# A two-layer graph network on one core: the order of the first loads, of the turned blocks behind Wk, and of the high parts beside Wq

## The chip, the cores and the metric

The kernel runs on one core of one Trainium2 chip. The metric is the time of one execution on the device in microseconds; a kernel's time is the median of several executions. The profile is of one further execution.

## The reference, cut to what matters

A layer has three parts: a graph convolution, a linear attention ("mix") and a mixture of experts, all on 625 nodes of 1024 features. The change lies in the first stages of the first layer:

```python
xn = _layernorm(x, axis=-1)                       # x is (625, 1024)
x = x + _L0_gnn_ref(xn, W, edge_weight, src, dst) + _L0_mix_ref(xn[None], Wq, Wk, Wv, proj)[0]
...
def _L0_mix_ref(x, Wq, Wk, Wv, proj):             # proj is (1024, 256)
    q, k, v = x @ Wq.T, x @ Wk.T, x @ Wv.T
    q_prime = elu(q @ proj) + 1
    k_prime = elu(k @ proj) + 1
    num = q_prime @ (k_prime.T @ v)
    return num / (q_prime.sum(-1, keepdims=True) + 1e-8)
...
def _L0_gnn_ref(x, W, edge_w, src, dst):          # 10625 edges
    return segment_sum((x @ W)[src] * edge_w[:, None], dst)
```

Later stages (16 experts and a shared one, the relational convolution of the second layer, its attention and its experts) follow in the same program.

## The kernel before

Every engine runs a program written out by hand as a list of calls (`t_...` for TensorE, `a_...` for ScalarE, `v_...` for VectorE, `p_...` for POOL, `sync` for SP, which issues nearly all loads). They are tied by semaphores: `q.wait_ge(signal, key)` waits until the step called key was signalled. Engines, and each queue of transfers, work in the order written.

Products are made in three parts, since each operand is split into a high and a low part: ScalarE copies a loaded chunk of weights to its high part (`a_high`), VectorE subtracts that from the chunk for the low part (`v_low`; for chunks `proj 1` and `Wk1` POOL does it), and TensorE then makes high x high, high x low and low x high (`mm3`, L199). A call of `a_high(q, key)` or `v_low(q, key)` does all chunks up to the one behind key, as there are two slots for the parts (`ws0`, `ws1`); a slot comes free when the products of the chunk before it have ended. The eight chunks of `Wk` each have a place of their own for the loaded data (`wk0` to `wk7`), those of `proj`, `Wq` and what follows share three (`wr0` to `wr2`), and a load into one of these waits for the low part of the chunk that lay there.

The order of the first stages:

- SP (`sync`) issues the indices, `cst` (128 columns of a unit matrix, `ident`, then 628 of a running index, `iota`), edge weights, `bcol`, `tri`, then the chunks in the order of use: proj, Wk, Wq, W0, WvT and so on. The five blocks of `x` (125 rows each; `shares` cuts each into loads of 112 and 13 rows) stand between chunks of Wk. POOL fills two scratch tensors with -1 (`scr_wedges`, `scr_edges`) from the tile `none`.
- VectorE sorts the edges by block of their source (`v_features`, from `v_buckets` to `v_index`), which gives `widx`; then POOL scatters the edges with 85 indirect transfers (`p_sort`) and reads them back as `se`. The first sum over edges, in the adjacency stage, uses `se`; `scr_edges` is written by a second scatter much later. Five small operations work out `off`, where the buckets begin, for the adjacency stage.
- TensorE makes `g` = Wk.T proj out of the chunks `Wk0` to `Wk7` (`t_feature`, 24 products per chunk, into four banks of PSUM that `ps.held` keeps).
- VectorE takes the statistics of each block of `x` (`v_stats`, L839; `v_aggregate`) between the low parts of Wk3, Wk4 and Wk5; `v_layernorm` then works out scale and shift for all blocks at once, ScalarE normalizes each block (`a_normalize`, L1175), TensorE turns it (`t_turn_norm`, L1157, 8 transposes into two banks), and ScalarE and VectorE take its high and low parts from the banks (`a_turned_norm`, L1191, and the loop in `v_layernorm`). There are four banks for turned blocks, so the third block waits until the first one's are emptied. Between them the quarters of `g` are kept in the same two parts (`a_keep`, `v_keep`).
- The mix stage (`t_mix0`) waits for the last quarter of `g`, makes xn g for the five blocks (`kf`), then `gq` = Wq.T proj out of eight chunks of Wq. Beside Wq, ScalarE and VectorE make elu + 1 of the five blocks of `kf` (`elu_pieces`: minimum, exponential, sum, high and low part). From `xk` on TensorE works through the rest of the mix, W0 and WvT, then comes the adjacency stage.

Of the kernel before, what the change touches and what calls it, by code (L numbers as in the profile page):

```python
# [3 lines left out]
ALU = mybir.AluOpType  # L4
# [10 lines left out]
N, D, T, TP = 625, 1024, 5, 125  # L15
# [4 lines left out]
NG, GC = 32, 3  # L20
# [219 lines left out]
class Program:  # L240
# [414 lines left out]
    def sync(self, e):  # L655
        q = Line(e, self.counting)
        a, m = self.a, self.m
        blocks = self.blocks()
        for i, n in enumerate(("src", "dst", "edge_type_8")):
            e.dma_start(m["ei"][0:TP, i * EC:(i + 1) * EC], a[n].rearrange("(p c) -> p c", p=TP)).then_inc(*self.landed(n).up(0))  # L660
        e.dma_start(m["cst"], a["cst"]).then_inc(*self.landed("cst").up(0))
        e.dma_start(m["w"][0:TP, :], a["edge_weight"].rearrange("(p c) -> p c", p=TP)).then_inc(*self.landed("edge_weight").up(0))
        e.dma_start(m["bcol"], a["bcol"]).then_inc(*self.landed("bcol").up(0))
        e.dma_start(m["tri"], a["tri"]).then_inc(*self.landed("tri").up(0))
        for c in self.W.all:
            for t in {("Wk", 2): (0, 1), ("Wk", 3): (2,), ("Wk", 4): (3,), ("Wk", 5): (4,)}.get(c.key, ()):
                for i, j in shares(TP):
                    e.dma_start(rows(self.x, T)[i:j, t, :], a["x"][t * TP + i:t * TP + j, :]).then_inc(*self.landed(f"x{t}").up(0))
            n = self.W.of[c.key] - self.W.of["root", 0, 0] - 4
            if 0 <= n < 24:  # L670
                self.s_store_tallies(q, self.tallies(blocks[n][2]))
            if c.raw_over:
                q.wait_ge(*self.low(c.raw_over.key))
            elif c.region == 1 and c.raw in ("er0", "er1"):
                q.wait_ge(self.s("x_plus_xn"), T - 1)
                q.wait_ge(self.landed("placed"), 2 * T - 1)
            elif c.region == 1:
                q.wait_ge(self.s("product"), self.last0)
                q.wait_ge(*self.low(self.last0))
            elif c.region == 2:  # L680
                q.wait_ge(*self.low(self.last1))
            dst = c.at.rearrange("p (k c) -> p k c", k=c.src.shape[1]) if len(c.src.shape) == 3 else c.at
            e.dma_start(dst, c.src).then_inc(*self.landed(c.raw).up(c.key))
        ov = self.out.rearrange("(t p) d -> p t d", p=TP)
        q.wait_ge(*self.ps.done(("w2", 0), T - 1))
        for i, j in shares(TP):
            e.dma_start(ov[i:j, :, 0:512], rows(self.x, T)[i:j, :, 0:512]).then_inc(*self.landed("out0").up(0))
        for t in range(T):
            q.wait_ge(*self.ps.done(("w2", 1), t))
            for i, j in shares(TP):  # L690
                e.dma_start(ov[i:j, t, 512:1024], rows(self.x, T)[i:j, t, 512:1024]).then_inc(*self.landed("out1").up(0))
        for h in range(2):
            q.wait_ge(self.landed(f"out{h}"), 0)
        e.nop()
# [154 lines left out]
    def t_features(self, q):  # L849
        self.t_count(q, "weighted", T, self.m["wssc"])  # L850
        self.ps.held = set(self.ps.take("Wk", 4))
        for o in range(KD):
            for t in {6: (0, 1), 7: (2, 3)}.get(o, ()):
                self.t_turn_norm(q, 0, t)
            self.t_feature(q, "Wk", o)
        self.t_turn_norm(q, 0, T - 1)
        self.ps.held = set()

    def t_feature(self, q, n, o):
# [26 lines left out]
    def t_chunk_ends(self, q):  # L886
        e, m, ps = q.e, self.m, self.ps
        b, = ps.take("chunks", 1)
        for emptied in ps.before("chunks"):
            q.wait_ge(*emptied)  # L890
        q.wait_ge(self.landed("cst"), 0)
        q.wait_ge(self.s("sorted"), "chunk ends")
        mm(e, ps.one(b, 128, 0, NCH + 1), m["ones"][0:NCH, :], m["dg"][0:NCH, :], True, True).then_inc(*self.s("sort_sums").up("chunks"))

# [12 lines left out]
    def a_features(self, q):  # L907
# [10 lines left out]
        for t in range(2, 4):  # L918
            self.a_normalize(q, 0, t)
        self.a_high(q, ("Wk", KD - 2))  # L920
        for t in range(2):
            self.a_turned_norm(q, 0, t)
        self.a_normalize(q, 0, T - 1)
        self.a_keep(q, "Wk", "g", range(2))
        for t in range(2, 4):
            self.a_turned_norm(q, 0, t)
        self.a_keep(q, "Wk", "g", range(2, 3))
        self.a_turned_norm(q, 0, T - 1)
        self.a_keep(q, "Wk", "g", range(3, 4))
        for t in range(T):  # L930
            self.a_norm(q, 0, t)

    def v_features(self, q):
# [33 lines left out]
        self.v_positions(q, "weighted", T, bk)  # L967
        self.v_index(q, bk, w_, NW, m["widx"], "widx")
        self.v_low(q, ("Wk", 1))
        off, at = m["off"][0:1, :], m["o2"][0:1, 0:NG]  # L970
        ts(e, at, self.iota[0:1, 0:NG], end[0:1, 0:1], None, ALU.is_ge).then_inc(*S.up())
        for b in range(1, T - 1):
            q.wait_ge(S)
            stt(e, at, self.iota[0:1, 0:NG], end[0:1, b:b + 1], at, ALU.is_ge, ALU.add).then_inc(*S.up())
        q.wait_ge(S)
        ts(e, off, at, float(NT), None, ALU.mult).then_inc(*S.up("off"))
        for t in range(T):
            q.wait_ge(self.landed(f"x{t}"), 0)
            for c in range(2):
# [3 lines left out]
                self.v_low(q, ("Wk", t + 1))  # L983
        self.xd = self.s("stats"), self.stats_at
        self.v_layernorm(q, 0)

    def v_buckets(self, q, nb, bucket, soh):

# [115 lines left out]
    def p_sort(self, q):  # L1104
# [1 line left out]
        q.wait_ge(self.s("sorted"), "none")  # L1106
        wedges = self.d_wedges.rearrange("(p c) f -> p (c f)", p=128)
        e.dma_start(wedges, m["none"][:, 0:NW * 4]).then_inc(*self.landed("no_edges").up(0))
        e.dma_start(self.d_edges.rearrange("(p c) f -> p (c f)", p=128), m["none"]).then_inc(*self.landed("no_edges").up(1))
        self.p_low(q, ("proj", 1))  # L1110
        self.p_low(q, ("Wk", 1))
        q.wait_ge(self.s("sorted"), "widx")
        q.wait_ge(self.s("sorted"), "dat")
        q.wait_ge(self.landed("no_edges"), 1)
        for c in range(EC):
            to = bass.IndirectOffsetOnAxis(ap=m["widx"][0:TP, c:c + 1].bitcast(U32), axis=0)
            e.indirect_dma_start(self.d_wedges, to, m["dat"][0:TP, 4 * c:4 * c + 4], None).then_inc(*self.landed("weighted_edges").up(c))
        q.wait_ge(self.landed("weighted_edges"), EC - 1)
        e.dma_start(m["se"], wedges).then_inc(*self.landed("sorted_edges").up(0))

    def p_scatter(self, q, part):
# [71 lines left out]
    def v_layernorm(self, q, L):  # L1193
# [41 lines left out]
        for t in range(T):  # L1235
            if t + 2 < T and not keep:
                norm(t + 2)
            if keep and t in (2, 4):
                self.v_keep(q, "Wk", "g", range(t - 2, t // 2 + 1))
            for j in range(2):  # L1240
                key = ("ln", L, t)
                src = ps.one(ps.group[key][j], 128, 0, 4 * TP).rearrange("p (k n) -> p k n", k=4)
# [1 line left out]
                q.wait_ge(*ps.done(key, j, "high"))  # L1244
                lo_of(e, Tl[c], src, Th[c]).then_inc(*ps.out(key, j, "low"))
        if keep:
            self.v_keep(q, "Wk", "g", range(3, 4))
            for t in range(T):
                norm_low(t)

# [111 lines left out]
    def a_mix0(self, q):  # L1362
# [1 line left out]
        pieces = self.elu_pieces()  # L1364
        self.a_high(q, ("Wq", 0))
        for o in range(KD):
            if o < T:
                self.a_elu_exp(q, pieces[o])
            self.a_high(q, ("Wq", o))
            if o < T:  # L1370
                self.a_elu_high(q, pieces[o])
        self.a_keep(q, "Wq", "gq")
        for k in range(KD):
            q.wait_ge(self.s("mix0_sums"), ("xk", k))
# [1668 lines left out]
```

## Time and profile before

| | |
|---|---|
| median of 3 runs | 2825.14 us (2825.01 to 2826.19) |
| the profiled execution, its own time | 2818.34 us |
| its span, from the first instruction to the last | 2816.5 us |
| mean granted clock of TensorE | 0.986 |
| TensorE products busy | 2679.4 us (95%) |
| VectorE busy | 1730.0 us (61%) |
| ScalarE busy | 1289.3 us (46%) |
| POOL busy | 536.3 us (19%) |

A share of busy time is a mean over stages. The chain that ended last follows back from the last instruction what released each step; the timeline lists one engine's instructions with the idle time ahead of each and what ended it. In the windows, PEclk is the clock granted to TensorE as a share of 2.4 GHz, and the DMA share is the mean over 16 engines.

### The profile page before, as it was taken

To read this page: it belongs to the slowest core of one execution; us is meant where nothing else is said; L and a number is where in the kernel's file an instruction comes from. 1 tells how busy PE (TensorE), PEld (TensorE's weight loads), DVE (VectorE), ACT (ScalarE), POOL (GpSimd) and SP (SyncE) were. 2 spreads that over 40 slices of the span, in tenths; PEclk is the share of its full clock that TensorE was granted. 3 is DMA by queue.
4 is the path that set the end of the run, shared out by engine and by line. 5 is a ranking of instruction groups with operands and counts; after the bars stand their busy time and mean duration, and the time that the engine had idled before them with its cause. 6 is when DMAs were issued, how large, how long until landed. Compare 5 with 4: busy or idle time off the path is not lost.

```text
span 2816.5 us, 35121 instructions
## 1 busy us (share of the span) xinstructions
PE 2679.4 (95%) x13835; PEld 2181.4 (77%) x13835; DVE 1730.0 (61%) x2059; ACT 1289.3 (46%) x1667; POOL 536.3 (19%) x504
## 2 busy tenths in 40 slices
PE   6999898999999999999989998999999999999999
PEld 6878787777767776766789997666788888788788
DVE  7479545788777887788655656887333333335353
ACT  4227223667666766677356666664111112112121
POOL 6759024422220000000110000443200000003100
PEclk9999999999999999999999999999999999999999
DMA  6233036999999999999721111555221122121222
GB/s 165 63 109 96 16 105 221 325 324 331 322 324 327 336 324 322 338 348 334 231 75 46 38 39 46 159 162 168 90 64 60 57 72 71 60 82 45 75 65 74
DMA packets 162910, 458.31 MB, mean 163 GB/s; under 512 B 26073, under 2 KB 54489, under 8 KB 162746
## 3 DMA queue, kind: packets, MB, share of 16 engines
q1 hardware_dynamic: 127834, 409.11, 42.6%
q0 software_dynamic: 20416, 33.77, 4.8%
q10 hardware_dynamic: 14496, 13.17, 1.4%
q8 instruction: 111, 1.82, 0.3%
q14 instruction: 53, 0.43, 0.1%
HBM read 412.13 MB, written 43.65 MB: 162 GB/s over the span
## 4 chain that ended last, share of the span: by engine, by line
PE 80%; DVE 9%; DMA 6%; ACT 3%; issue 2%; SPq 0%; DVEq 0%; POOL 0%; ACTq 0%; POOLq 0%
PE ps L199 78%; DMA er<-in_wd 4%; DVE es_l L224 2%; ACT es_h L705 2%; DVE od L216 1%; DMA yg<-scr_eo,sgi 1%; DVE Aw L212 1%; PE ps L1157 1%; DVE ws_l L224 1%; PE ps L1896 0%; DMA er<-in_wg 0%; ACT ws_h L705 0%; DVE x L212 0%; DMA wk<-in_Wk 0%; DVE zq_h L2384 0%
## 5 line engine op out<-in xcount | busy, mean ns | idle before, releaser
L224 DVE TENSOR_TENSOR es_l<-er,es_h 128x1408 fp32r<-128x1408 f32 (+1 forms) x455 | 653.8, 1445 | 190.2 <-ACT es_h L705 184.5
L705 ACT ACTIVATE es_h<-er 128x1408 fp32r<-128x1408 f32 (+1 forms) x455 | 563.6, 1242 | 256.5 <-PE ps L199 178.2
L705 ACT ACTIVATE ws_h<-wr 128x1024 fp32r<-128x1024 f32 x170 | 178.8, 1054 | 674.1 <-PE ps L199 673.7
L224 DVE TENSOR_TENSOR ws_l<-wr,ws_h 128x1024 fp32r<-128x1024 f32 x168 | 209.5, 1248 | 345.8 <-ACT ws_h L705 345.5
L199 PE MATMUL ps<-ws_h,T_h 128*125 128x512 f32 x880 | 356.6, 405 | 0.0
L199 PE MATMUL ps<-ws_h,T_l 128*125 128x512 f32 x880 | 348.0, 395 | 0.0
L199 PE MATMUL ps<-ws_l,T_h 128*125 128x512 f32 x880 | 347.9, 395 | 0.0
L199 PE MATMUL ps<-es_h,xe_h 128*98 128x512 f32 (+1 forms) x768 | 208.6, 380 | 12.9 <-DVE es_l L224 9.9
L199 PE MATMUL ps<-es_h,xe_l 128*98 128x512 f32 (+1 forms) x768 | 205.2, 375 | 0.0
L199 PE MATMUL ps<-es_l,xe_h 128*98 128x512 f32 (+1 forms) x768 | 205.2, 375 | 0.0
L199 PEld LDWEIGHTS ps<-ws_h,T_l 128*125 128x125 f32 x880 | 163.5, 186 | 41.8
L199 PEld LDWEIGHTS ps<-ws_h,T_h 128*125 128x125 f32 x880 | 163.8, 186 | 41.1 <-DVE ws_l L224 0.8
L199 PEld LDWEIGHTS ps<-ws_l,T_h 128*125 128x125 f32 x880 | 163.3, 186 | 37.7
L199 PEld LDWEIGHTS ps<-es_h,xe_h 128*98 128x98 f32 x768 | 119.8, 163 | 59.8 <-DVE es_l L224 17.6
L199 PEld LDWEIGHTS ps<-es_l,xe_h 128*98 128x98 f32 x768 | 125.4, 163 | 38.4
L199 PEld LDWEIGHTS ps<-es_h,xe_l 128*98 128x98 f32 x768 | 125.3, 163 | 38.4
L199 PE MATMUL ps<-T_h,ws_h 128*128 128x314 f32 x656 | 152.7, 310 | 1.0 <-DVE ws_l L224 0.7
L199 PE MATMUL ps<-T_l,ws_h 128*128 128x314 f32 x656 | 150.5, 307 | 0.0
L199 PE MATMUL ps<-T_h,ws_l 128*128 128x314 f32 x640 | 146.2, 307 | 0.0
L220 DVE SCALAR_TENSOR_TENSOR acc<-acc,same,ps 128x314 int16<-128x314 int16 x244 | 120.9, 537 | 33.8 <-PE ps L199 28.5
L220 DVE SCALAR_TENSOR_TENSOR ua<-ps,m,ua 125x512 f32<-125x512 f32 x80 | 60.0, 750 | 126.0 <-PE ps L199 126.0
L199 PE MATMUL ps<-es_h,heT_h 128*98 128x512 f32 x352 | 117.0, 414 | 17.3 <-DVE es_l L224 13.5
(449 smaller groups left out, 5273.8 us busy)
## 6 DMA issues: line engine op xcount, KB each, us to landing
er<-in_wg SPq DMA_DIRECT2D x128, 704.0 KB
er<-in_wu SPq DMA_DIRECT2D x128, 704.0 KB
er<-in_wd SPq DMA_DIRECT2D x176, 512.0 KB
wr<-in_rel SPq DMA_DIRECT2D x64, 512.0 KB
scr_adj<-acc SPq DMA_DIRECT2D x123, 157.0 KB, 2.5
wr<-in_Wqkv SPq DMA_DIRECT2D x24, 512.0 KB
wr<-in_gate SPq DMA_DIRECT2D x16, 512.0 KB
wr<-in_w SPq DMA_DIRECT2D x13, 512.0 KB
```

Of the source, the lines that this page charges most:

```text
L199: return e.matmul(out, l, r, start=start, stop=stop, skip_group_check=True)
L212: return e.tensor_tensor(out, x, y, op)
L216: return e.tensor_scalar(out, x, s1, s2, op0) if op1 is None else e.tensor_scalar(out, x, s1, s2, op0, op1)
L220: return e.scalar_tensor_tensor(out=out, in0=x, scalar=s, in1=y, op0=op0, op1=op1)
L224: return e.tensor_tensor(lo, src, hi.bitcast(F32), ALU.subtract)
L705: q.e.activation(c.hi, c.at, ACT.Copy).then_inc(*self.s("high").up(c.key))
L1157: ins = e.transpose(ps.one(bs[k // 4], 128, (k % 4) * TP, TP), buf[t][:, k * 128:(k + 1) * 128], self.ident[0:TP, 0:TP])
```

## The change

In the first loads, only columns 128 to 176 of `cst` are loaded at the start; the other columns follow ahead of Wk6 under the signal `cst_all`, for which TensorE waits ahead of the first turned block. Block 2 of `x` is issued ahead of Wk2, block 3 ahead of Wk3, block 4 ahead of Wk4. POOL issues the filling of `scr_edges` as its scatter comes to edge column 30, and waits for it ahead of the read-back. On VectorE the five operations for `off` move behind the first layernorm.

Of the turned blocks, block 0 is turned ahead of Wk6's products, blocks 1 and 2 ahead of Wk7's, blocks 3 and 4 behind them (before: 0 and 1, then 2 and 3, then 4). ScalarE and VectorE keep three quarters of `g` behind block 2 and the last one between blocks 3 and 4.

Beside Wq, ScalarE makes the high part of the next chunk ahead of the exponential of the block, and not behind it.

```diff
--- before.py
+++ after.py
@@ -658,12 +658,15 @@
         blocks = self.blocks()
         for i, n in enumerate(("src", "dst", "edge_type_8")):
             e.dma_start(m["ei"][0:TP, i * EC:(i + 1) * EC], a[n].rearrange("(p c) -> p c", p=TP)).then_inc(*self.landed(n).up(0))
-        e.dma_start(m["cst"], a["cst"]).then_inc(*self.landed("cst").up(0))
+        e.dma_start(m["cst"][:, 128:176], a["cst"][:, 128:176]).then_inc(*self.landed("cst").up(0))
         e.dma_start(m["w"][0:TP, :], a["edge_weight"].rearrange("(p c) -> p c", p=TP)).then_inc(*self.landed("edge_weight").up(0))
         e.dma_start(m["bcol"], a["bcol"]).then_inc(*self.landed("bcol").up(0))
         e.dma_start(m["tri"], a["tri"]).then_inc(*self.landed("tri").up(0))
         for c in self.W.all:
-            for t in {("Wk", 2): (0, 1), ("Wk", 3): (2,), ("Wk", 4): (3,), ("Wk", 5): (4,)}.get(c.key, ()):
+            if c.key == ("Wk", 6):
+                for i, j in ((0, 128), (176, 128 + NT)):
+                    e.dma_start(m["cst"][:, i:j], a["cst"][:, i:j]).then_inc(*self.landed("cst_all").up(0))
+            for t in {("Wk", 2): (0, 1, 2), ("Wk", 3): (3,), ("Wk", 4): (4,)}.get(c.key, ()):
                 for i, j in shares(TP):
                     e.dma_start(rows(self.x, T)[i:j, t, :], a["x"][t * TP + i:t * TP + j, :]).then_inc(*self.landed(f"x{t}").up(0))
             n = self.W.of[c.key] - self.W.of["root", 0, 0] - 4
@@ -850,10 +853,12 @@
         self.t_count(q, "weighted", T, self.m["wssc"])
         self.ps.held = set(self.ps.take("Wk", 4))
         for o in range(KD):
-            for t in {6: (0, 1), 7: (2, 3)}.get(o, ()):
+            for t in {6: (0,), 7: (1, 2)}.get(o, ()):
+                q.wait_ge(self.landed("cst_all"), 0)
                 self.t_turn_norm(q, 0, t)
             self.t_feature(q, "Wk", o)
-        self.t_turn_norm(q, 0, T - 1)
+        for t in range(3, T):
+            self.t_turn_norm(q, 0, t)
         self.ps.held = set()
 
     def t_feature(self, q, n, o):
@@ -888,7 +893,7 @@
         b, = ps.take("chunks", 1)
         for emptied in ps.before("chunks"):
             q.wait_ge(*emptied)
-        q.wait_ge(self.landed("cst"), 0)
+        q.wait_ge(self.landed("cst_all"), 0)
         q.wait_ge(self.s("sorted"), "chunk ends")
         mm(e, ps.one(b, 128, 0, NCH + 1), m["ones"][0:NCH, :], m["dg"][0:NCH, :], True, True).then_inc(*self.s("sort_sums").up("chunks"))
 
@@ -918,15 +923,14 @@
         for t in range(2, 4):
             self.a_normalize(q, 0, t)
         self.a_high(q, ("Wk", KD - 2))
-        for t in range(2):
+        self.a_turned_norm(q, 0, 0)
+        self.a_normalize(q, 0, T - 1)
+        for t in range(1, 3):
             self.a_turned_norm(q, 0, t)
-        self.a_normalize(q, 0, T - 1)
-        self.a_keep(q, "Wk", "g", range(2))
-        for t in range(2, 4):
-            self.a_turned_norm(q, 0, t)
-        self.a_keep(q, "Wk", "g", range(2, 3))
+        self.a_keep(q, "Wk", "g", range(3))
+        self.a_turned_norm(q, 0, 3)
+        self.a_keep(q, "Wk", "g", range(3, 4))
         self.a_turned_norm(q, 0, T - 1)
-        self.a_keep(q, "Wk", "g", range(3, 4))
         for t in range(T):
             self.a_norm(q, 0, t)
 
@@ -967,13 +971,6 @@
         self.v_positions(q, "weighted", T, bk)
         self.v_index(q, bk, w_, NW, m["widx"], "widx")
         self.v_low(q, ("Wk", 1))
-        off, at = m["off"][0:1, :], m["o2"][0:1, 0:NG]
-        ts(e, at, self.iota[0:1, 0:NG], end[0:1, 0:1], None, ALU.is_ge).then_inc(*S.up())
-        for b in range(1, T - 1):
-            q.wait_ge(S)
-            stt(e, at, self.iota[0:1, 0:NG], end[0:1, b:b + 1], at, ALU.is_ge, ALU.add).then_inc(*S.up())
-        q.wait_ge(S)
-        ts(e, off, at, float(NT), None, ALU.mult).then_inc(*S.up("off"))
         for t in range(T):
             q.wait_ge(self.landed(f"x{t}"), 0)
             for c in range(2):
@@ -983,6 +980,13 @@
                 self.v_low(q, ("Wk", t + 1))
         self.xd = self.s("stats"), self.stats_at
         self.v_layernorm(q, 0)
+        off, at = m["off"][0:1, :], m["o2"][0:1, 0:NG]
+        ts(e, at, self.iota[0:1, 0:NG], end[0:1, 0:1], None, ALU.is_ge).then_inc(*S.up())
+        for b in range(1, T - 1):
+            q.wait_ge(S)
+            stt(e, at, self.iota[0:1, 0:NG], end[0:1, b:b + 1], at, ALU.is_ge, ALU.add).then_inc(*S.up())
+        q.wait_ge(S)
+        ts(e, off, at, float(NT), None, ALU.mult).then_inc(*S.up("off"))
 
     def v_buckets(self, q, nb, bucket, soh):
 
@@ -1106,16 +1110,18 @@
         q.wait_ge(self.s("sorted"), "none")
         wedges = self.d_wedges.rearrange("(p c) f -> p (c f)", p=128)
         e.dma_start(wedges, m["none"][:, 0:NW * 4]).then_inc(*self.landed("no_edges").up(0))
-        e.dma_start(self.d_edges.rearrange("(p c) f -> p (c f)", p=128), m["none"]).then_inc(*self.landed("no_edges").up(1))
         self.p_low(q, ("proj", 1))
         self.p_low(q, ("Wk", 1))
         q.wait_ge(self.s("sorted"), "widx")
         q.wait_ge(self.s("sorted"), "dat")
-        q.wait_ge(self.landed("no_edges"), 1)
+        q.wait_ge(self.landed("no_edges"), 0)
         for c in range(EC):
+            if c == 30:
+                e.dma_start(self.d_edges.rearrange("(p c) f -> p (c f)", p=128), m["none"]).then_inc(*self.landed("no_edges").up(1))
             to = bass.IndirectOffsetOnAxis(ap=m["widx"][0:TP, c:c + 1].bitcast(U32), axis=0)
             e.indirect_dma_start(self.d_wedges, to, m["dat"][0:TP, 4 * c:4 * c + 4], None).then_inc(*self.landed("weighted_edges").up(c))
         q.wait_ge(self.landed("weighted_edges"), EC - 1)
+        q.wait_ge(self.landed("no_edges"), 1)
         e.dma_start(m["se"], wedges).then_inc(*self.landed("sorted_edges").up(0))
 
     def p_scatter(self, q, part):
@@ -1235,8 +1241,8 @@
         for t in range(T):
             if t + 2 < T and not keep:
                 norm(t + 2)
-            if keep and t in (2, 4):
-                self.v_keep(q, "Wk", "g", range(t - 2, t // 2 + 1))
+            if keep and t > 2:
+                self.v_keep(q, "Wk", "g", (range(3), range(3, 4))[t - 3])
             for j in range(2):
                 key = ("ln", L, t)
                 src = ps.one(ps.group[key][j], 128, 0, 4 * TP).rearrange("p (k n) -> p k n", k=4)
@@ -1244,7 +1250,6 @@
                 q.wait_ge(*ps.done(key, j, "high"))
                 lo_of(e, Tl[c], src, Th[c]).then_inc(*ps.out(key, j, "low"))
         if keep:
-            self.v_keep(q, "Wk", "g", range(3, 4))
             for t in range(T):
                 norm_low(t)
 
@@ -1364,11 +1369,9 @@
         pieces = self.elu_pieces()
         self.a_high(q, ("Wq", 0))
         for o in range(KD):
-            if o < T:
-                self.a_elu_exp(q, pieces[o])
             self.a_high(q, ("Wq", o))
             if o < T:
-                self.a_elu_high(q, pieces[o])
+                self.a_elu(q, pieces[o])
         self.a_keep(q, "Wq", "gq")
         for k in range(KD):
             q.wait_ge(self.s("mix0_sums"), ("xk", k))
```

## Rows read from the trace of the kernel before

**Rows 1.** The page's chain that ended last, by engine
```profile
PE 80%; DVE 9%; DMA 6%; ACT 3%; issue 2%; SPq 0%; DVEq 0%; POOL 0%; ACTq 0%; POOLq 0%
```

**Rows 2.** The same chain in order of time (start us, us, what)
```profile
48.94 1.04 PE ps L1157 x8
...
51.15 2.87 PE ps L199 x24
...
57.46 18.90 PE ps L199 x144
...
92.12 44.03 PE ps L199 x318
```

**Rows 3.** Timeline of ScalarE, Wk chunks (start, us, instruction, [idle before <-releaser])
```profile
25.34 1.06 ACT L705 ACTIVATE ws_h<-wk 128x1024 fp32r<-128x1024 f32 x1 [3.23 <-DMA wk<-in_Wk]
...
29.74 1.06 ACT L705 ACTIVATE ws_h<-wk 128x1024 fp32r<-128x1024 f32 x1 [3.34 <-DMA wk<-in_Wk]
...
34.36 1.06 ACT L705 ACTIVATE ws_h<-wk 128x1024 fp32r<-128x1024 f32 x1 [3.56 <-DMA wk<-in_Wk]
...
42.11 1.04 ACT L705 ACTIVATE ws_h<-wk 128x1024 fp32r<-128x1024 f32 x1
```

**Rows 4.** Timeline of TensorE: three products behind a wait
```profile
29.72 0.39 PE L199 MATMUL ps<-proj_h,ws_h 128*128 128x256 f32 x1 [1.94 <-DVE ws_l L224]
...
57.46 0.39 PE L199 MATMUL ps<-g_h,T_h 128*125 128x256 f32 x1 [2.58 <-DVE g_l L224]
...
87.69 0.39 PE L199 MATMUL ps<-proj_h,ws_h 128*128 128x256 f32 x1 [1.29 <-DVE ws_l L224]
```

**Rows 5.** Timelines of POOL and VectorE: the sorted edges' issue and first use
```profile
174.25 0.61 POOL L1119 DMA_DIRECT2D se<-scr_wedges  x1 [1.55 <-DMA scr_wedges<-dat,widx]
...
208.21 0.23 DVE L1462 CAST sw_h<-se 128x96 fp32r<-128x96 f32 x1
```

**Rows 6.** DMA queues, 0 to 4 us, then 4 to 8: packets, MB, share
```profile
q1 hardware_dynamic: 368, 0.17, 35.2%
...
q0 software_dynamic: 123, 0.43, 26.2%
```

**Rows 7.** Windows: busy us per engine, granted clock (PEclk), DMA share, GB/s
```profile
core 0: us, PE busy (x) PEld busy (x) DVE busy (x) ACT busy (x) POOL busy (x), PEclk, DMA share, GB/s
...
10.00:12.00 2.00, 0.00 (x0) 0.00 (x0) 1.23 (x1) 1.71 (x2) 0.00 (x0) 1.00 1.03 422
...
20.00:22.00 2.00, 2.00 (x16) 2.00 (x16) 1.93 (x3) 0.95 (x1) 0.00 (x0) 1.00 0.99 209
...
32.00:34.00 2.00, 2.00 (x11) 2.00 (x11) 1.59 (x4) 0.00 (x0) 1.70 (x2) 0.50 1.05 343
...
58.00:60.00 2.00, 2.00 (x12) 2.00 (x11) 2.00 (x3) 2.00 (x3) 1.73 (x1) 0.55 0.06 2
...
60.00:62.00 2.00, 2.00 (x13) 2.00 (x12) 2.00 (x2) 2.00 (x3) 1.97 (x1) 0.59 0.07 2
...
84.00:88.00 4.00, 2.71 (x22) 2.50 (x22) 2.41 (x4) 1.37 (x2) 2.73 (x3) 1.00 0.53 135
```

**Rows 8.** Timeline of VectorE before the first layernorm
```profile
24.76 0.79 DVE L220 SCALAR_TENSOR_TENSOR o<-cst,lg,o 1x32 f32<-1x32 f32 x3
...
38.15 0.17 DVE L216 TENSOR_SCALAR r<-mv 125x5 f32<-125x5 f32 x1
```

**Rows 9.** Timelines of ScalarE and VectorE, one round beside Wq
```profile
85.01 0.42 ACT L1355 ACTIVATE hx<-hx 125x256 f32<-125x256 f32 x1 [1.02 <-DVE hx L216]
...
85.33 1.04 ACT L705 ACTIVATE ws_h<-wr 128x1024 fp32r<-128x1024 f32 x1
...
88.00 0.42 ACT L1360 ACTIVATE kf_h<-hx 125x256 fp32r<-125x256 f32 x1 [1.63 <-DVE hx L220]
...
86.41 1.23 DVE L224 TENSOR_TENSOR ws_l<-wr,ws_h 128x1024 fp32r<-128x1024 f32 x1 [1.43 <-ACT ws_h L705]
...
87.55 0.42 DVE L220 SCALAR_TENSOR_TENSOR hx<-ps,hx 125x256 f32<-125x256 f32 x1
```

## The prediction, made before the changed kernel was run

> **What bounds the kernel now.** I read the chain that ended last first: TensorE is 80% of it, VectorE 9%, a transfer 6% [rows 1]. Most of the chain is products back to back, and the change touches none of those. So I read the chain again in order of time for the first 140 us, to see where products wait [rows 2]. Three stretches there are not TensorE. Until the chunk `Wk5` (chunk o of `Wk`) has landed, the chain is loads: ScalarE's high part of Wk3, Wk4 and Wk5 each starts the moment its chunk lands, at 25.34, 29.74 and 34.36 us [rows 3]. Next comes normalizing, turning and splitting the blocks, until the first product with `g` at 57.46. The third is the stage of Wq, where TensorE stands still three times, for 1.29 us in the row shown (1.15 and 1.30 in the other two) [rows 4], until 92.12, from where it runs for 44.03 us without a stop [rows 2].
>
> From 92 us on I looked for anything that is tied to the clock on the wall and not to TensorE. I found one candidate, the scatter of the weighted edges on POOL: its read-back `se` is issued at 174.25 and first used at 208.21 [rows 5]. It has more than 25 us to spare after landing. The expert weights wait for products, so their stream moves with them. What is gained before 92 us should therefore reach the end whole.
>
> **Part 1, less ahead of the first weights.** Ahead of proj and Wk, 378 KB of `cst` become a slice of 24 KB, and the 246 KB filling of `scr_edges` moves behind thirty scatters. Price of the filling: from 4 to 8 us the software queue moved the 0.43 MB of both fillings and took 26.2% of the engines for it, which is 1.05 us of all sixteen; `scr_edges` is 0.25 MB of that (128 rows of 492 floats), so 0.6 us [rows 6]. Price of `cst`: 128 rows of 756 floats, 0.39 MB, at the 422 GB/s that proj reaches are 0.92 us [rows 7]. The slice still has 128 rows. The 368 small packets of the first 4 us took 35.2% of sixteen engines, 61 ns each, so 128 cost 0.49 us and the saving is 0.43 us [rows 6]. I take 0.6 + 0.43, about 1.05 us. The bounds are 0.4 us (the filling hides in gaps of the other queue) and 1.45 us (all 0.61 MB at 422 GB/s, the slice free).
> On the slice, the Trainium skill ("DMA: Bandwidth & Descriptors", Specifications) says that rows under 512 B do not reach the line rate. The 61 ns packets agree; by bytes alone the slice would cost 0.06 us and the sum would be 0.43 us better.
>
> The other pieces of `cst` now go ahead of Wk6. That costs their own 0.9 us plus some, but ScalarE takes Wk6 only after two blocks are normalized, at 42.11 [rows 3], so they hide in some 5 us; without that cover they would cost 1 us.
>
> **Part 2, x sooner.** Block 2 passes Wk2, block 3 Wk3, block 4 Wk4; all of x still passes Wk5. While x flows the engines are full at 209 GB/s, half the 422 of weights alone [rows 7]. One chunk and one block take 4.40 and 4.62 us (the steps of rows 3), so a block is about 2.2 us. Wk2, Wk3 and Wk4 land 2.2 us later by order and 1.05 earlier by part 1: about 22.1, 26.4 and 30.8. Wk5 has the same bytes ahead as before, less part 1: 33.3. VectorE's order is the low part of Wk5, then the statistics of block 4, then the variance at 38.15 [rows 8]. So the variance moves with Wk5, by 1.05 us, and x sooner adds nothing of its own. The five small `off` operations leave VectorE; three of them take 0.79 us [rows 8], so all five some 1.3. They free 1.3 us where it will wait for later chunks, and cost 1.3 us behind the last `norm_low`, beside products of `g` that run 14 us longer: nothing either way. On SP the two new issues stand ahead of Wk6 and what follows; Wk5 and x are issued before them.
>
> **Part 3, blocks turned.** Today blocks 2 and 3 are turned between Wk6 and Wk7: the first at 48.94, when block 0's banks come free, and Wk7's products start at 51.15 [rows 2]. That is two blocks of 1.04 us. Afterwards block 1 is turned in the wait before 48.94, only block 2 lies between, and Wk7 starts at once after it: 1.15 us sooner. Behind Wk7 two blocks follow instead of one, but the keep of `g`'s last quarter, for which the product with `g` waits, now stands ahead of the last block on both ScalarE and VectorE. So one turn, two copies, two subtractions and one keep remain, as today: 54.02 to 57.46, 3.44 us [rows 2, 4]. The last block's turn hides under the copies. I take 1.15 us, bounds 0 (TensorE waits for block 1's banks before the third turn) and 1.3.
>
> **The clock beside part 3.** Today TensorE waits 2.58 us before 57.46, and then the granted clock is 0.55 and 0.59 for the four microseconds from 58 to 62 [rows 4, 7]; at 1.2 instead of 2.4 GHz for part of it, that loses 2 x 0.45 + 2 x 0.41 = 1.7 us. Afterwards a turned block fills a microsecond of that wait and 1.5 us are left. After a wait of 1.94 us (before 29.72) the clock fell too, to 0.50 [rows 4, 7]; through the three waits of Wq it stayed at 1.00 [rows 7]. 1.5 is nearer to 1.29 than to 1.94, so I take that the clock holds and 1.7 us come back; the bounds are 0 and 1.7.
>
> **Part 4, beside Wq.** Per chunk ScalarE does exponential, high part of the next chunk, high part of the ELU; VectorE does minimum, low part, sum, ELU's low part. Today the exponential (85.01) waits for the minimum, the high part follows at 85.33, the low part at 86.41, the sum at 87.55, ELU's high part at 88.00, its low part and the next minimum behind that, and the round is 4.43 us [rows 4, 9] (87.69 to 92.12 at TensorE). Products of a chunk take 2.87 us [rows 2], so 1.55 us are lost per round, ramp included. Afterwards the high part goes first. The round closes from high part to low part (1.08), to sum (1.14), to ELU's high part (0.45), to the next high part (0.33, as 85.01 to 85.33): 3.0 us [rows 9]. VectorE's low part of the ELU and its minimum (0.46 each) now run beside the high part. The first round moves too, since the high part of Wq3 may start when Wq1's products have ended and its slot is free. Worked through chunk by chunk on the old clock, Wq5's products start at 87.93 instead of 92.12: 4.2 us. Bounds: 3.0 (each round 0.4 longer) and 4.3 (no wait left). The loads keep up: the chunk asked for when Wq3's low part ends, near 83.2, has moved by 88 (0.53 of 4 us busy, 135 GB/s [rows 7]), under 4.8 us, and its high part would come some 6.8 us after the asking.
>
> **Sum.** 1.05 + 1.15 + 1.7 + 4.2 = 8.1 us off the profiled execution: its span of 2816.5 becomes 2808.4, its own time of 2818.3 becomes 2810.2. The median of the runs shown, 2825.14, lies 6.8 us above that own time; I take the difference along: 2817.0.
>
> **Rivals.**
> *The clock gives nothing back.* The 1.5 us wait still lowers it, or the waits of 1.5 to 1.65 us that I work out ahead of Wk2, Wk3 and Wk4 lower it earlier. For: 1.94 us was enough [rows 4, 7]. Gain 6.4 us, 2818.7. The Trainium skill ("TensorE: Matmul & The Clock Gate", A second HAM failure mode) has short idles between groups make the clock swing; by that rule this rival would be the likelier, while Wq's stage with its waits at clock 1.00 speaks against it.
> *The loads move nothing.* x's slow packets make Wk5 no earlier, or the fillings were hidden anyway. For: the engines are full at half rate. Then parts 3 and 4 with half the clock remain, 6.2 us: 2818.9.
> *Wq's round finds another bound* (late chunk, slot not free): parts 1 to 3 only, 3.9 us, 2821.2. Against: the loads' slack above.
> *Slower.* Later Wk2 to Wk4 starve TensorE until the clock falls to its lower level and stays there from Wk3 to Wk7. Five chunks then take up to 2.87 us more each, 14.4 us; waits that I work out in that stretch (1.5 before Wk4, 2.6 around blocks 0 and 1, 0.4 before block 2) take up 4.5. The 9.9 left stand against parts 1, 3, 4 (6.4): 3.5 us slower, 2828.6. It decides against the change from four slow chunks on, and passes 0.2% only if some of the products with `g` are slow too. Against: today a fall lasts under 4 us each time [rows 7].
>
> **How the numbers follow.** Forecast 45%, no clock 28%, loads nothing 12%, Wq bound elsewhere 7%, slower 4%, anything else 4%. The time is the forecast's, 2817.0. The range's lower end is every upper bound together, 8.75 us, one fall of the clock less in some later stage, 1.7 us, and the 1.2 us by which the three runs differ: 2813.5. Its upper end takes in the fourth case with the same 1.2 us, 2822.4. Outside lie the slower case, the odd rest and the edges of the others, not over two tenths. 0.2% is 5.65 us, about what a measurement here can tell from no change: 2819.5 is the border. Under it lie nine tenths of the forecast, two thirds of the second case and two fifths of the third: 0.65. Slower by as much: 0.03. The rest: 0.32.
>
> **What would show it.** Wk5's high part near 33.3; Wk7's products near 49.0; first product with `g` near 55.2, clock 1.00 behind it; rounds of 3.0 us in Wq; the long run of TensorE from about 84. It is wrong if Wk5 lands as late as today, if the clock sits near 0.5 for several slices before 50 us, or if later stages (adjacency, experts) do not start sooner by what Wq's end shows.

## The result, and the profile after

The changed kernel took 2808.24 us in the median of seven executions (2803.42 to 2822.72), the kernel before 2822.55 beside it (seven, 2820.02 to 2826.19): ratio 0.9953, 95% interval 0.9936 to 0.9970. So it is faster, by 0.5%: 13.3 us by the ratio, 14.3 by the medians, 12.4 by the means. The time lies 5.3 us under the low end of the predicted range. The profiled execution, with a span of 2820.9 us, is the slowest of the seven; it tells where the order of the work changed, and not what the change is worth.

The chain by engine has hardly moved [rows 1]:
```profile
PE 78%; DVE 10%; DMA 6%; ACT 3%; issue 3%; another core or an unknown queue 0%; SPq 0%; POOL 0%; DVEq 0%; ACTq 0%
```
ScalarE's timeline of the changed kernel, the high parts of Wk2 to Wk5 and the first normalized block:
```profile
22.92 1.06 ACT L708 ACTIVATE ws_h<-wk 128x1024 fp32r<-128x1024 f32 x1 [6.83 <-DMA wk<-in_Wk]
26.87 1.06 ACT L708 ACTIVATE ws_h<-wk 128x1024 fp32r<-128x1024 f32 x1 [2.89 <-DMA wk<-in_Wk]
30.13 1.06 ACT L708 ACTIVATE ws_h<-wk 128x1024 fp32r<-128x1024 f32 x1 [2.21 <-DMA wk<-in_Wk]
32.80 1.06 ACT L708 ACTIVATE ws_h<-wk 128x1024 fp32r<-128x1024 f32 x1 [1.61 <-PE ps L199]
...
38.37 2.37 ACT L1181 ACTIVATE lnx<-x,shift,nrm 125x1024 f32<-125x1024 f32 x2 [1.36 <-DVE nrm L212]
```
Wk3 starts later than before (26.87 against 25.34), Wk5 1.56 us sooner [rows 3]. TensorE's timeline, three products behind a wait:
```profile
42.99 0.58 PE L199 MATMUL ps<-proj_h,ws_h 128*128 128x256 f32 x1 [2.20 <-DVE ws_l L224]
...
57.35 0.39 PE L199 MATMUL ps<-g_h,T_h 128*125 128x256 f32 x1 [2.27 <-ACT g_h L904]
...
87.61 0.39 PE L199 MATMUL ps<-proj_h,ws_h 128*128 128x256 f32 x1 [1.30 <-DVE ws_l L224]
```
The first, ahead of Wk6's products, was about half as long in the kernel before, where block 1 was turned in it:
```profile
44.46 0.39 PE L199 MATMUL ps<-proj_h,ws_h 128*128 128x256 f32 x1 [1.07 <-DVE ws_l L224]
```
In the windows of the changed kernel the granted clock falls to its lower level (1.2 GHz) in that wait, and is at the upper one (2.4 GHz) where it was 0.55 before [rows 7]:
```profile
42.00:44.00 2.00, 1.01 (x4) 1.01 (x5) 0.94 (x1) 2.00 (x3) 1.69 (x2) 0.54 0.07 2
44.00:46.00 2.00, 2.00 (x12) 2.00 (x11) 1.07 (x1) 2.00 (x4) 1.39 (x2) 0.50 0.06 2
46.00:48.00 2.00, 2.00 (x11) 2.00 (x11) 1.37 (x5) 0.96 (x1) 1.70 (x2) 0.50 0.12 3
48.00:50.00 2.00, 2.00 (x16) 2.00 (x15) 0.00 (x0) 0.32 (x1) 1.70 (x2) 0.76 0.07 2
...
58.00:60.00 2.00, 2.00 (x19) 2.00 (x18) 2.00 (x3) 2.00 (x3) 1.70 (x2) 1.00 0.13 3
```
Beside Wq, ScalarE's timeline has the high part, then the exponential, then the ELU's high part; the round is 2.99 us (77.83 to 80.82), until the high part of Wq5 has to wait ("remote": the profile's rows do not name what ended that wait):
```profile
77.83 1.04 ACT L708 ACTIVATE ws_h<-wr 128x1024 fp32r<-128x1024 f32 x1
78.94 0.42 ACT L1360 ACTIVATE hx<-hx 125x256 f32<-125x256 f32 x1
80.50 0.42 ACT L1365 ACTIVATE kf_h<-hx 125x256 fp32r<-125x256 f32 x1 [1.14 <-issue]
80.82 1.04 ACT L708 ACTIVATE ws_h<-wr 128x1024 fp32r<-128x1024 f32 x1
...
85.24 1.06 ACT L708 ACTIVATE ws_h<-wr 128x1024 fp32r<-128x1024 f32 x1 [1.33 <-remote]
```

### The profile page after: what moved, and what is told of

Its sections match the earlier page's. It is cut to its first block, busy times and chain, and to the rows that moved or that the text cites. A ratio compares the mean times of both kernels' runs of the same rounds, so it can differ in the third digit from the quotient of the medians.

```text
span 2820.9 us, 35125 instructions
## 1 busy us (share of the span) xinstructions
PE 2676.9 (95%) x13835; PEld 2178.2 (77%) x13835; DVE 1727.9 (61%) x2059; ACT 1289.3 (46%) x1667; POOL 535.0 (19%) x504
## 4 chain that ended last, share of the span: by engine, by line
PE 78%; DVE 10%; DMA 6%; ACT 3%; issue 3%; another core or an unknown queue 0%; SPq 0%; POOL 0%; DVEq 0%; ACTq 0%
PE ps L199 76%; DMA er<-in_wd 4%; DVE es_l L224 2%; ACT es_h L708 2%; DVE od L216 1%; DMA er<-in_wg 1%; DVE Aw L212 1%; DVE ws_l L224 1%; DVE x L212 1%; PE ps L1899 0%; DMA wk<-in_Wk 0%; DMA yg<-scr_eo,sgi 0%; PE ps L1163 0%; DVE T_l L224 0%
```

## The experiments

One span scatters too much to compare, so each trace is cut at five marks. A is the time to the start of the first normalized block (the loads); B runs from there to the first product with `g` (the turned blocks); C on to ScalarE's high part of Wq2 (the products with `g`); D on to its copies of `gq` (the rest of the stage of Wq); E on to the first cast of `se` in the adjacency stage. All in us, one trace per row:

| kernel | A | B | C | D | E |
|---|---|---|---|---|---|
| before | 39.83 | 17.63 | 18.99 | 24.71 | 107.05 |
| before, again | 38.03 | 17.63 | 19.05 | 24.71 | 113.83 |
| x sooner alone | 39.83 | 17.63 | 17.44 | 24.71 | 112.78 |
| cst and filling alone | 36.55 | 17.63 | 18.98 | 25.94 | 112.70 |
| all the loads | 35.48 | 17.63 | 18.73 | 25.95 | 113.58 |
| turned blocks alone | 39.56 | 18.29 | 17.44 | 24.72 | 114.08 |
| Wq alone | 38.84 | 17.63 | 19.04 | 21.15 | 113.61 |
| changed | 38.37 | 18.98 | 17.46 | 22.60 | 110.55 |
| changed, again | 35.12 | 17.53 | 18.99 | 22.72 | 113.26 |
| changed, third | 35.66 | 17.50 | 18.98 | 21.38 | 115.63 |
| 0, 1 ahead of Wk6 | 37.97 | 16.46 | 17.46 | 22.45 | 108.04 |
| the same, again | 35.09 | 16.46 | 17.43 | 21.53 | 115.91 |
| the same, filling at column 70 | 36.65 | 16.46 | 17.47 | 21.89 | 113.24 |
| the same, W0 sooner | 38.21 | 16.46 | 17.47 | 21.05 | 107.46 |

**The changed kernel again** (no edit).


> The changed kernel once more, to size the gain. By the sum of the prediction it is 8.1 us under the kernel before (ratio 0.9971); by the first result it is 13.3 us under it (0.9953). In the trace the long run of TensorE should begin near 84 us where the clock holds between Wk5 and Wk7, and near 87 us where it falls there.


2815.32 us, ratio 0.9972 [0.9956, 0.9988], twelve executions. The difference of the means is 7.7 us, where the first seven gave 12.4. ScalarE waits in the stage of Wq in this trace too, for Wq6 and Wq7.

**Wq alone.**
```diff
-                self.a_elu_exp(q, pieces[o])
             self.a_high(q, ("Wq", o))
             if o < T:
-                self.a_elu_high(q, pieces[o])
+                self.a_elu(q, pieces[o])
```


> Only the order beside Wq is changed. Prediction: 4.2 us less (ratio 0.9985), rounds of 3.0 us. Rival, that the excess over the forecast sits beside or behind Wq: 8 to 9 us less (0.997). If a later wait takes the gain back: no difference.


2820.11 us, 0.9992 [0.9978, 1.0005]. D falls by 3.56 us. Its rounds on ScalarE's timeline are some 3.0 us to the end, without the wait above:
```profile
82.27 1.05 ACT L705 ACTIVATE ws_h<-wr 128x1024 fp32r<-128x1024 f32 x1
...
85.26 1.04 ACT L705 ACTIVATE ws_h<-wr 128x1024 fp32r<-128x1024 f32 x1
```

**All the loads** (`cst`, filling, x, `off`).
```diff
-        e.dma_start(m["cst"], a["cst"]).then_inc(*self.landed("cst").up(0))
+        e.dma_start(m["cst"][:, 128:176], a["cst"][:, 128:176]).then_inc(*self.landed("cst").up(0))
...
-            for t in {("Wk", 2): (0, 1), ("Wk", 3): (2,), ("Wk", 4): (3,), ("Wk", 5): (4,)}.get(c.key, ()):
+            for t in {("Wk", 2): (0, 1, 2), ("Wk", 3): (3,), ("Wk", 4): (4,)}.get(c.key, ()):
...
+            if c == 30:
+                e.dma_start(self.d_edges.rearrange("(p c) f -> p (c f)", p=128), m["none"]).then_inc(*self.landed("no_edges").up(1))
```


> Only the first loads are changed (most of cst and the filling later, x sooner, the off operations later). Prediction: 1.05 us less (0.9996), the variance at 37.1 us. Rival, that the excess sits in the loads: 5 to 6 us less (0.998).


2820.78 us, 0.9991 [0.9976, 1.0006]. A is 4.35 us shorter than in the first trace of before, not 1.05. D is 1.24 us longer, here and with `cst` and the filling alone: TensorE's signals that the products of the last two chunks are done come 3.77 us apart (3.76 in the other trace), where 24 products take 2.87.

**Turned blocks alone** (with the order of ScalarE and VectorE that belongs to it).
```diff
-            for t in {6: (0, 1), 7: (2, 3)}.get(o, ()):
+            for t in {6: (0,), 7: (1, 2)}.get(o, ()):
...
```


> Only the order of the turned blocks and of the kept quarters of g is changed. Prediction: 1.15 us less, 2.85 with the clock that comes back (0.9996 to 0.9990). Rival, that the excess sits here: 6 us less (0.998).


2821.78 us, 0.9989 [0.9970, 1.0007]. B is 0.66 us longer. TensorE's timeline and a window show the wait and the clock of the changed kernel again:
```profile
44.19 0.58 PE L199 MATMUL ps<-proj_h,ws_h 128*128 128x256 f32 x1 [2.26 <-DVE ws_l L224]
```
```profile
44.00:46.00 2.00, 1.81 (x8) 1.81 (x9) 0.14 (x1) 2.00 (x4) 1.70 (x2) 0.50 0.12 3
```
None of the three parts alone can be told from no change; their means give 2.0 (loads), 2.4 (turned blocks) and 2.8 us (Wq), together 7.2, each plus or minus 2.8 to 3.3.

**The kernel before again** (no edit).


> The kernel before, unchanged, timed against itself and profiled a second time. Theory A (an execution of this kernel scatters by several us, and three runs or one profile say less than the prediction took): ratio 1.000 with an interval of about 0.0013 to either side, single times spread over 15 us or more, and the second trace differs from the first behind 100 us: from the first xk product to the first adjacency product some 114 to 117 us, as in all five traces of changed kernels, instead of the 110.3 us of the first trace. Theory B (the change itself lengthens the stage from xk to the adjacency, which gives back some 4 to 6 us of what is gained before it): the stage takes 110 to 111 us again.


2823.10 us over twelve, against 2824.14 over 21 beside it: 1.0002 [0.9985, 1.0019]; single times from 2815.65 to 2833.94. E is 6.8 us longer than in the first trace. Two things make it: copies of `xk` on ScalarE come every 2.25 us, while TensorE's rows go on at their pace of some 1.77 us per group, and then TensorE's rows stand still ahead of W0's second chunk and the clock falls:
```profile
105.72 0.38 ACT L1375 ACTIVATE xk_h<-ps 128x256 fp32r<-128x256 f32 x1 [1.85 <-PE ps L199]
107.97 0.38 ACT L1375 ACTIVATE xk_h<-ps 128x256 fp32r<-128x256 f32 x1 [1.86 <-remote]
```
```profile
138.97 0.79 PE L199 MATMUL ps<-ws_h,T_h 128*125 128x512 f32 x1 [4.50 <-DVE ws_l L224]
```
```profile
140.00:142.00 2.00, 2.00 (x6) 1.61 (x5) 2.00 (x1) 0.00 (x0) 1.73 (x1) 0.50 0.88 242
```
Not all of the 4.50 us need be idleness: the products whose rows end at 134.47 are signalled only at 137.26. This stretch is long in the changed kernel too, but it is nothing that the change gives back: the first trace of before was a lucky one.

**x sooner alone** and **`cst` and filling alone**: the two halves of the loads. The first has the line of x from the diff above, and `off` moved; the second has the rest.


> The kernel before with x issued sooner and the five off operations moved, and nothing else. Theory of the prediction: the first normalized block stays where it was, 39.8 us, within 0.5. Rival (x sooner lets weights and slow rows of x flow side by side, which is where the loads' 4.5 us come from): the high part of Wk5 starts near 31 instead of 34.36 us, the first normalized block near 36.5.

> The kernel before with the narrow first load of cst and the later filling, x as before. Theory of the prediction: Wk5's high part 1.05 us sooner, 33.3, the first normalized block at 38.8. Rival (x sooner carries the gain): no more than 1 us. Second rival (the bytes ahead of the weights cost more than at full rate): 3 us or more, the first normalized block at 36.8 or sooner.


2819.82 and 2821.22 us, one execution each. With x sooner A stays at 39.83 although Wk5 starts at 33.53; with `cst` and the filling Wk5 starts at 31.08 and A is 36.55. The first is no sign that Wk5 does not matter: x sooner made Wk4 2.09 us later (31.83), and VectorE then has no idle time from Wk4's low part at 32.92 to the variance at 38.15, so Wk4 sets the variance in place of Wk5. TensorE waited 2.38 us ahead of Wk2's products there, and the clock fell at 25.97. ScalarE's high part of Wk5 in the one and in the other:
```profile
33.53 1.06 ACT L705 ACTIVATE ws_h<-wk 128x1024 fp32r<-128x1024 f32 x1 [0.64 <-DMA wk<-in_Wk]
```
```profile
31.08 1.06 ACT L708 ACTIVATE ws_h<-wk 128x1024 fp32r<-128x1024 f32 x1 [4.03 <-PE ps L199]
```
The trace with x sooner also has TensorE's wait ahead of the first product with `g` [rows 4] nearly to the hundredth, 2.57 us, with the clock at its upper level behind it; C is 1.54 us shorter, with nothing changed in that stretch:
```profile
57.46 0.38 PE L199 MATMUL ps<-g_h,T_h 128*125 128x256 f32 x1 [2.57 <-DVE g_l L224]
```
```profile
58.00:60.00 2.00, 2.00 (x19) 2.00 (x18) 2.00 (x3) 2.00 (x3) 1.73 (x1) 1.00 0.07 2
```

**Blocks 0 and 1 ahead of Wk6** in the changed kernel, twice, beside **the changed kernel a third time**.
```diff
-            for t in {6: (0,), 7: (1, 2)}.get(o, ()):
+            for t in {6: (0, 1), 7: (2,)}.get(o, ()):
```


> The changed kernel with one line put back in part: blocks 0 and 1 are turned ahead of Wk6, block 2 ahead of Wk7, blocks 3 and 4 behind. Theory A (the second turned block ahead of Wk6 is what kept TensorE's clock up there): the wait ahead of Wk6's products is about 1.1 us instead of 2.2, the granted clock stays at 1.00 through Wk6 and Wk7 instead of 0.50 to 0.54, Wk7's products start some 1.5 to 2.5 us sooner behind the first normalized block than in the changed kernel, and the time is 1 to 2.5 us under the changed kernel's, a ratio near 0.996. Theory B (the wait sits elsewhere, since the third turn needs block 0's banks): the wait and the fall of the clock move behind Wk6, ahead of block 2, and the time is that of the changed kernel, 0.9966.

> Blocks 0 and 1 ahead of Wk6, block 2 ahead of Wk7, blocks 3 and 4 behind, a second time, now beside the changed kernel. If the clock ahead of Wk6 is worth what the traces say (18.98, 17.53 and 18.29 us from the first normalized block to the first product with g against 16.46), it is 1 to 2.5 us under the changed kernel of this call in the median, the stretch is 16.46 us again and the granted clock 1.00 from 28 to 66 us. If the first comparison was chance, the two are within 1 us of each other, and the clock falls somewhere.

> The changed kernel once more, beside the versions with block 1 turned ahead of Wk6. If its time scatters about one mean, the ratio to the kernel before lies between 0.9953 and 0.9972, that is 7.5 to 12.5 us, and the trace shows again a wait of 2.2 us ahead of Wk6's products with the granted clock near 0.5 behind it, 17.5 to 19.0 us from the first normalized block to the first product with g.


2812.65 us, 0.9956 [0.9942, 0.9971], then 2812.49, 0.9965 [0.9947, 0.9983]; the changed kernel beside the second one 2814.95, 0.9973 [0.9958, 0.9988]. Whether this version is faster than the changed kernel the times leave open (means 2.7 us apart, plus or minus 3.9). The stages are clear: B is 16.46 us in all four traces of this order, against 17.50 to 18.98, and the granted clock is 1.00 from 28 to 66 us in each. TensorE's waits and a window of the first of them:
```profile
42.60 0.39 PE L199 MATMUL ps<-proj_h,ws_h 128*128 128x256 f32 x1 [1.07 <-DVE ws_l L224]
...
54.43 0.39 PE L199 MATMUL ps<-g_h,T_h 128*125 128x256 f32 x1 [1.73 <-DVE g_l L224]
```
```profile
44.00:46.00 2.00, 1.74 (x15) 1.53 (x13) 1.46 (x4) 2.00 (x4) 1.70 (x2) 1.00 0.13 3
```
In the second and third traces of the changed kernel the clock fell at both places, ahead of Wk6 and behind a wait of 2.02 and 2.10 us ahead of the first product with `g`; the third:
```profile
54.00:56.00 2.00, 2.00 (x12) 2.00 (x11) 2.00 (x3) 2.00 (x4) 1.70 (x2) 0.50 0.13 3
```

**The filling at column 70** of that version.
```diff
-            if c == 30:
+            if c == 70:
```


> The version with block 1 ahead of Wk6, in which the filling of scr_edges is issued at edge column 70 instead of 30, so that it leaves the stage of Wq (near 145 us instead of 73). Theory A (the filling delays Wq's late chunks): ScalarE no longer waits 1.3 and 2.0 us for Wq6 and Wq7, and from the high part of Wq2 to the copies of gq it is 21.2 us, as with the Wq part alone, instead of 22.45 to 22.7. Theory B (the three places for loaded chunks are too few at rounds of 3.0 us, since a chunk lands some 8 us after it is asked for): the waits stay, 22.4 to 22.7.


2812.08 us, one execution. The filling now starts at 142.06 us, D is 21.89, and ScalarE still waits, for Wq7:
```profile
86.93 1.06 ACT L708 ACTIVATE ws_h<-wr 128x1024 fp32r<-128x1024 f32 x1 [3.31 <-remote]
```
Neither theory is right, since no load is late. A high part waits for two things: its chunk, and a free slot, that is, the products of the chunk two before it. The packets and semaphores of the changed kernel's first trace give (us):

| high part of | load issued | chunk moved | products two before: rows end | signalled | high part starts |
|---|---|---|---|---|---|
| Wq5 | 77.16 | 80.27 | 83.35 | 85.16 | 85.24 |
| Wq6 | 80.16 | 83.52 | 86.31 | 88.90 | 88.98 |

The view of the DMA queues from 78 to 80.5 us has the whole of Wq5 (0.52 MB):
```profile
q1 hardware_dynamic: 144, 0.52, 71.2%
```
It is the same for every such wait of Wq5 to Wq7 in the first two traces of the changed kernel and in the two of this order that have one: each start follows a signal of TensorE by 0.08 or 0.09 us, and the chunk had landed 2.4 us before or more. In the trace here Wq7 had landed at 84.05, and the signal came at 86.84.

**W0's second chunk sooner** in that version.
```diff
+        self.a_high(q, ("W0", 0, 0))
         for piece in pieces[T:]:
             self.a_elu(q, piece)
...
+        self.v_low(q, ("W0", 0, 0))
         for piece in pieces[T:]:
             self.v_elu(q, piece)
```


> The version with block 1 ahead of Wk6, in which ScalarE and VectorE make the parts of W0's second chunk ahead of the pieces of qf instead of behind them. Theory A (TensorE's wait of 1.5 to 4.5 us ahead of that chunk, and the fall of the clock behind it in four traces, come from the order on ScalarE): the wait is gone, the clock stays at 1.00 from 130 to 150 us, and the time is 2 to 5 us under that of the version without it, a ratio near 0.995 or below. Theory B (the products before it are slow in those executions, and the rows of TensorE only show it there): the wait moves behind qf and the time stays within 1 us.


2809.01 us, 0.9956 [0.9940, 0.9972], seven executions; the mean is 5.5 us under that of the changed kernel beside it (plus or minus 3.5), so this version beats that one and the kernel before. Against the same order without W0 sooner it is 2.9 us, plus or minus 3.6, which leaves open what this edit is worth in time. In its trace TensorE no longer waits there, E is 107.46 us although `xk` is slow here too (2.25 us from copy to copy), and the clock stays up. ScalarE's timeline and a window:
```profile
109.94 1.05 ACT L708 ACTIVATE ws_h<-wr 128x1024 fp32r<-128x1024 f32 x1
```
```profile
134.00:136.00 2.00, 2.00 (x11) 1.57 (x10) 2.00 (x2) 0.69 (x1) 1.70 (x2) 1.00 0.19 29
```

## Why the prediction was wrong, step by step

**The range: "the 1.2 us by which the three runs differ".** This step failed. Three executions of the kernel before lay within 1.2 us; 96 of them in the experiments reach from 2811.95 to 2835.78, with a standard deviation of 5.2 us. A median of seven then has room for some 5 us (1.25 x 5.2 / sqrt 7 is 2.5, twice that). The first seven executions of the changed kernel had a mean granted clock of 0.9873, the next twelve and twelve 0.9857 and 0.9861, the kernel before 0.9859 and 0.9857; in runs of before 0.001 of clock goes with 2.9 us, so the 0.0014 that the seven were ahead go with some 4 us. The later medians, 2815.32 and 2814.95, lie in the range: that the first one did not was in part chance. All 31 executions against all 96: the means differ by 9.5 us, plus or minus 2.2. That the sum of 8.1 us lies within this is luck. Three traces of the change against two of before give 2.55 (A), -0.37 (B), 0.54 (C) and 2.48 us (D), together 5.2, where the terms were 1.05, 1.15, 1.7 and 4.2; the other 4.3 us of the difference do not show in these stages, and the prediction had put nothing elsewhere.

**"I take 0.6 + 0.43, about 1.05 us" (loads).** Too small. A is 39.07 us in the mean of the four traces with the old loads (38.03 to 39.83) and 36.57 in the nine with the new `cst` and filling (35.09 to 38.37): 2.5 us, plus or minus 1.2, so clearly more than 1.05, and most likely above the upper bound of 1.45. Part of it is there at the first chunk of proj, ahead of all of x: its high part starts at 9.46 in the mean of the four and at 7.75 in that of the nine. The first trace of before, and `cst` and filling alone:
```profile
9.60 1.06 ACT L705 ACTIVATE proj_h<-wr 128x1024 fp32r<-128x1024 f32 x1 [7.37 <-DMA wr<-in_proj]
```
```profile
7.25 1.06 ACT L708 ACTIVATE proj_h<-wr 128x1024 fp32r<-128x1024 f32 x1 [5.01 <-DMA wr<-in_proj]
```
At Wk1 it is 1.3 us and at Wk5 2.7; what adds to it between them stays open. That x sooner adds nothing of its own holds by its one trace, but not "the variance moves with Wk5": Wk5 was 0.83 us sooner there and the variance, bound by Wk4, where it had been. Which of `cst` and filling carries more was not tried, and one trace of each could not tell, since A varies by 1.8 and 3.3 us for the same order.

**"Afterwards block 1 is turned in the wait before 48.94 ... 1.15 us sooner" (turned blocks).** Here a wait was missed: the trace of before has 1.07 us left ahead of Wk6's products, and the turn of block 1 fills the rest. Moving it away left 2.20 to 2.26 us, and in all four traces of that order the clock fell in that wait; in the first, Wk6's 24 products and the two turns behind them then take 42.99 to 50.25. B came out 0.45 us longer in the mean of the four (18.98, 17.53, 17.50, 18.29), not 1.15 shorter. With block 1 back ahead of Wk6, so that one block less is turned ahead of Wk7, it is 1.17 shorter: the term as it was worked out. The prediction watched the clock where it expected to mend it, and not where it lengthened a wait. Wk7's products came at 50.25, not near 49.0.

**"I take that the clock holds and 1.7 us come back".** The price is nearly right: C is 17.43 to 17.47 us where the clock holds and 18.73 to 19.05 where it falls, some 1.5. But in two of the three traces of the whole change it fell again. The step that failed is the length of the wait: forecast at 1.5 us, it was 2.02 to 2.27. The rival of the clock was borne out in those two. The Trainium skill ("TensorE: Matmul & The Clock Gate", A second HAM failure mode) says that short idles between groups of products make the clock swing; the two traces agree, with waits of 2.02 and 2.10 us. The length of one wait does not settle it: 2.27 did not lower the clock in the first trace, and 2.57 or 2.58 us lowered it in five traces of six. The rival's other half, a fall while the first chunks come in, was seen in the first trace of the change, where a wait worked out at 1.5 to 1.65 us, the one ahead of Wk2's products, was 2.85; the clock was low from 25.08 to 28.49:
```profile
25.29 0.58 PE L199 MATMUL ps<-proj_h,ws_h 128*128 128x256 f32 x1 [2.85 <-DVE ws_l L224]
```

**"Wq5's products start ... 4.2 us" (Wq).** The round of 3.0 us was right, measured 2.99. Alone the part gave 3.56 us in D; together with the others 2.0 to 3.3 in the three traces of the change. The loads did keep up: Wq5 had moved 3.1 us after its issue and Wq6 3.4, where 4.8 were allowed for. What failed is "Products of a chunk take 2.87 us": in the first trace of the change the signals of Wq1 to Wq5 come 3.03, 4.52, 3.74 and 2.34 us apart, and each high part waits for the signal that frees its slot. This is the "slot not free" of the rival given 7%; with it D gave 2.1 and 2.0 us in two of the three traces. The old round of 4.43 us had room for it: in the second trace of before, signals 3.73 to 3.78 us apart cost nothing that the rounds show. Why products are signalled so late stays open.

**Later stages.** "What is gained before 92 us should therefore reach the end whole" could not be read from one pair of traces: the adjacency starts at 207.96 instead of 208.21, and in the second trace of before at 213.25. To the copies of `gq` the three traces of the change are 5.2 us ahead of the two of before (95.10 against 100.29). The timed gain of 9.5 us is more; from the first cast of `se` to the end the traces of one and the same kernel reach from 2595.4 to 2612.9 us, so where the other 4 arise stays open.

## What to carry to other kernels

A few executions that agree are no measure of scatter: run the old kernel against itself, or cut traces at marks and compare stage by stage: B was 17.63 us in six traces of the old order to a hundredth, while the total moves by 10. Where a stage scatters too, as A does, take several traces. Before work is moved out of a wait, look for every wait that it now fills, since a wait made longer can cost the clock of all products behind it. A faster round uses up the room that had hidden late signals of the engine it waits for. Where a row does not name what ended a wait, look when the load landed and when the signal came before either is blamed.

## What the runs showed of the hardware that was not expected

Waits in TensorE's rows of 1.07 to 1.35 us around Wk6 never lowered the granted clock; 1.94 or 1.95 ahead of a chunk of Wk, near 28 to 30 us, lowered it in one trace of five, 2.20 to 2.26 ahead of Wk6 in four of four, 1.72 to 1.83 ahead of the first product with `g` in none of five. Ahead of W0's second chunk, 3.51 us did not lower it, and 3.55 us in another trace did.

In stretches, most of them from some 72 us on, products are signalled more slowly than TensorE's rows show, with or without the change, at a granted clock of 1.00. In the second trace of before, the signals of a chunk's 24 products come 3.73, 3.77 and 3.78 us apart between 74.63 and 85.91, where its rows take 2.88. The copies of `xk` come every 2.25 us in nearly every trace (1.78 in the mean of the first trace of before), while TensorE's rows keep their spacing of 0.118 us per product. Either the products are slower than the rows show or their signals come later; the rows do not tell which. The Trainium skill ("TensorE: Matmul & The Clock Gate", Part 1) tells of a limiter that passes 13 of 16 clock pulses once three cores of a die run dense products, and says that one or two busy cores never trip it; an estimate by it makes 2.18 us of 1.77. This kernel uses one core, and the clock in all 14 traces has only the values 1.00 and 0.50, which speaks against it; what the other cores of the die did is not on record.
